# A gated attention and FP4 feed-forward layer: the down result turned by DMA in two 16-bit planes, with the load stage and the scores reworked

## What was changed

The result of the down product is no longer transposed by TensorE, save for the last batch. GpSimd copies the two 16-bit halves of yt's f32 words into two planes (split_y), four DMA transposes turn them (turn_y), and GpSimd joins the halves again in fin (join_y). The next batch's down product now waits for the scaled copy yt, not for the copy out of the transposed bank. The weights, Wo and the first x are transposed by DMA too, the weights in an interleaved order of rows; Wo is scaled and split first. State, action and the low part of action are f16 and not 32-bit, and the scores of the first query tile cover 128 columns, not 256. The normalised x goes to a tensor of its own, xq, so the next x is loaded earlier. For the last batch, ScalarE squares and applies tanh straight from PSUM, VectorE makes the low part of h, and x is loaded once for all tiles. The call lists of all engines are new; some up rescales move to ScalarE. The diff, cut to its core:

```diff
-        w_gu = sb("w_gu", [P, KT, 2 * INNER], F16)
-        wd = sb("wd", [P, STEPS, HID], F16)
-        wo_hi = sb("wo_hi", [P, KT, HID], F16)
-        wo_lo = sb("wo_lo", [P, KT, HID], F16)
+        w_all = sb("w_all", [P, STEPS, 3 * KT, P], F16)
+        wo16 = sb("wo16", [P, 2, KT, HID], F16)
         wsa_hi = sb("wsa_hi", [P, KT, 2 * RANK], F16)
...
+        y_planes = sb("y_planes", [P, KT, 2, SEQ], U16)
+        y_turn = sb("y_turn", [P, 2, TT, HID], U16)
+        xq = sb("xq", [P, TT, HID], F32)
         x16 = sb("x16", [P, 2, 2, KT, SEQ], F16)
-        state = sb("state", [2 * RANK, SEQ], F32R)
-        action = sb("action", [2 * RANK, SEQ], F32R)
-        a_lo = sb("a_lo", [2 * RANK, SEQ], F32R)
+        state = sb("state", [2 * RANK, SEQ], F16)
+        action = sb("action", [2 * RANK, SEQ], F16)
+        a_lo = sb("a_lo", [2 * RANK, SEQ], F16)
...
+                def turn_wo(t):
+                    sp.wait_ge(wolo_done, t + 1)
+                    dst = wo16[:, :, :, t * P:(t + 1) * P].rearrange("p a k n -> p (a k) n")
+                    sp.dma_start_transpose(dst, wo_parts[:, t, :, :].rearrange("p a h -> p (a h)"))\
+                      .then_inc(wo_turned, 16)
+                def turn_w(c):
+                    p = (c + 1) // 2
+                    sp.wait_ge(value_scaled, c + 1)
+                    sp.dma_start_transpose(w_all[:, c, :, :], values[:, p % 2, c - chunks(p)[0], :])\
+                      .then_inc(w_turned[c], 16)
+                def turn_y(k):
+                    sp.wait_ge(yp_done, 4 * (b - 1) + k + 1)
+                    wait(sp, ycopy_done, 4 * (b - 1))
+                    dst = y_turn[:, :, :, k * P:(k + 1) * P].rearrange("p a t n -> p (a t) n")
+                    sp.dma_start_transpose(dst, y_planes[:, k, :, :].rearrange("p a n -> p (a n)"))\
+                      .then_inc(y_turned[k], 16)
+                def load_last():
+                    sp.wait_ge(xn_done, 4 * BATCH)
+                    sp.dma_start(xn[:, :, :], x_v[BATCH - 1]).then_inc(xin_loaded, 16)
...
-            for t in range(TT):
-                pe.wait_ge(xn_done, t + 1)
-                for k in range(KT):
-                    last = nc.tensor.transpose(x0_bank[k][:, t * P:(t + 1) * P], xn[:, t, k * P:(k + 1) * P],
-                                               ident[:, :])
...
-            def fill(kind, c):
...
-                bank = fill_bank(kind, c)
-                home = values[:, (c // 2 if kind == "X" else c) % 2, :, :]
-                for n, (half, g) in enumerate(blocks):
-                    last = nc.tensor.transpose(bank[:, :].bitcast(F16)[:, n * P:(n + 1) * P],
-                                               home[:, half, g * P:(g + 1) * P], ident16[:, :])
...
-            for k in range(KT):
-                pe.wait_ge(xtlo_done, k + 1)
-                for t in range(KT):
-                    last = nc.tensor.transpose(wo_bank[k][:, t * P:(t + 1) * P],
-                                               att[:, t, k * P:(k + 1) * P], ident[:, :])
-                last.then_inc(wo_fill, 1)
...
-                        wait(pe, ycopy_done, 4 * (at - 1) + k + 1)
+                        wait(pe, yt_done[k], at)
...
-                        cols = max(2 * P, (n + 1) * P)
+                        cols = (n + 1) * P
...
+                up(1, 1)
                 aux_half(3, 0)
-                tokens_back(0)
-                up(1, 1)
+                up(1, 2)
                 aux_half(3, 1)
                 gate(1, 3)
-                tokens_back(1)
-                tokens_back(2)
-                gate(2, 0)
...
-                tokens_back(3)
...
+            def x_high(B, t):
+                if B >= BATCH:
+                    return
+                act.wait_ge(xn_done, 4 * B + t + 1)
+                wait(act, x_turned[t], 16 * B)
+                nc.scalar.activation(x_parts[:, t, 0, :], xq[:, t, :], ACT.Copy, scale=XSCALE).then_inc(xhi_done, 1)
+            def scale_values(c):
+                p = (c + 1) // 2
+                act.wait_ge(value_ready, p + 1)
+                own = values[:, p % 2, c - chunks(p)[0], :]
+                nc.scalar.activation(own, own, ACT.Copy, scale=VALUE).then_inc(value_scaled, 1)
...
-                nc.scalar.activation(state[0:RANK, :], bank[0:RANK, :], ACT.Copy).then_inc(sa_hi, 1)
-                nc.scalar.activation(action[0:RANK, :], bank[RANK:2 * RANK, :], ACT.Copy).then_inc(sa_hi, 1)
+                nc.scalar.activation(state[0:RANK, :], bank[0:RANK, :], ACT.Copy, scale=V_SCALE).then_inc(sa_hi, 1)
+                nc.scalar.activation(action[0:RANK, :], bank[RANK:2 * RANK, :], ACT.Copy, scale=V_SCALE).then_inc(sa_hi, 1)
...
+            def wo_scale(t):
+                act.wait_ge(w_scale_done, 1)
+                nc.scalar.activation(in_lanes(wo_scaled[:, t, :]), by_lanes(att[:, t, :]), ACT.Copy, scale=w_scale[:, 0:1])\
+                    .then_inc(wo_scaled_done, 1)
+            def wo_high(t):
+                act.wait_ge(wo_scaled_done, t + 1)
+                nc.scalar.activation(wo_parts[:, t, 0, :], wo_scaled[:, t, :], ACT.Copy).then_inc(wo_split, 1)
...
-                def copy_y(t):
-                    act.wait_ge(y_back, 4 * (b - 1) + t + 1)
-                    wait(act, stored[t], 16 * (b - 1))
-                    nc.scalar.activation(fin[:, t, :], y[t][:, :], ACT.Copy).then_inc(ycopy_done, 1)
...
+                def square_y(t):
+                    act.wait_ge(y_back, t + 1)
+                    wait(act, sq_done, 4 * (b - 1) + t)
+                    wait(act, msq_done, 8 * (b - 1))
+                    nc.scalar.activation(junk[:, :], y[t][:, :], ACT.Square, accum_out=ssq[:, t:t + 1])\
+                        .then_inc(sq_done, 1)
+                def tanh_y(t):
+                    act.wait_ge(r2_done, 4 * (b - 1) + t + 1)
+                    if t >= 2:
+                        act.wait_ge(fa_done, 4 * (b - 1) + t + 1)
+                    nc.scalar.activation(last_tanh(t), y[t][:, :], ACT.Tanh, scale=r2[:, t:t + 1]).then_inc(ytanh_done, 1)
+                def hidden_high(i):
+                    G = STEPS * b + i
+                    act.wait_ge(h_done, G + 1)
+                    act.wait_ge(down_done, 4 * (G - 2))
+                    act.wait_ge(hlo_done, G)
...
+                wait(dve, xlo_done, 4 * (B - 1) + t + 1)
+                nc.vector.tensor_scalar(in_lanes(xq[:, t, :]), by_lanes(xn[:, t, :]), mv[:, t, 0:1], rstd[:, t:t + 1],
+                                        ALU.subtract, ALU.mult).then_inc(xn_done, 1)
+            def x_low(B, t):
+                if B >= BATCH:
+                    return
+                dve.wait_ge(xhi_done, 4 * B + t + 1)
+                nc.vector.scalar_tensor_tensor(x_parts[:, t, 1, :], xq[:, t, :], XSCALE, x_parts[:, t, 0, :],
+                                               ALU.mult, ALU.subtract).then_inc(xlo_done, 1)
...
             def state_action_low(B, bank):
                 dve.wait_ge(sa_hi, 2 * B + 2)
-                nc.vector.tensor_tensor(state[RANK:2 * RANK, :], bank[0:RANK, :], state[0:RANK, :].bitcast(F32),
-                                        ALU.subtract).then_inc(sa_lo, 1)
-                nc.vector.tensor_tensor(a_lo[0:RANK, :], bank[RANK:2 * RANK, :], action[0:RANK, :].bitcast(F32),
-                                        ALU.subtract).then_inc(sa_lo, 1)
...
+                def half_y(t):
+                    k = 4 * (b - 1) + t
+                    dst = fin[:, t, :]
+                    dve.wait_ge(stored[t], 16 * (b - 1))
+                    if t < 2:
+                        dve.wait_ge(ytanh_done, k + 1)
+                        dve.wait_ge(r2s_done, k + 1)
+                        nc.vector.scalar_tensor_tensor(dst, y[t][:, :], r2s[:, t:t + 1], att[:, t, :], ALU.mult,
+                                                       ALU.mult).then_inc(fa_done, 1)
+                    else:
+                        dve.wait_ge(sq_done, k + 1)
+                        nc.vector.tensor_tensor(dst, y[t][:, :], att[:, t, :], ALU.mult).then_inc(fa_done, 1)
...
+                def hidden_low(i):
+                    G = STEPS * b + i
+                    dve.wait_ge(hhi_done, G + 1)
+                    nc.vector.tensor_tensor(h_lo[:, h_slot(G), :], h32[:, G % 2, :], h_hi[:, h_slot(G), :],
+                                            ALU.subtract).then_inc(hlo_done, 1)
...
+                def split_y(k):
+                    pool.wait_ge(yt_done[k], b)
+                    wait(pool, y_turned[k], 16 * (b - 1))
+                    src = yt[:, k, :].bitcast(U16).rearrange("p (n a) -> p a n", a=2)
+                    nc.gpsimd.tensor_copy(y_planes[:, k, 0, :], src[:, 0, :])
+                    nc.gpsimd.tensor_copy(y_planes[:, k, 1, :], src[:, 1, :]).then_inc(yp_done, 1)
+                def join_y(t):
+                    for k in range(KT):
+                        pool.wait_ge(y_turned[k], 16 * b)
```

(285 more changed lines are left out.)

1289 lines of the change are left out of this document (594 added, 695 removed).

## What the kernel has to compute

```
x                      # [16, 512, 512] f32
xn = layernorm(x)
# attention branch, per batch
state, action = xn @ Ws, xn @ Wa            # rank 64
weights = softmax(causal(state @ action.T / 8))
s = (weights @ xn) @ Wo.T + bo
# feed-forward branch: 4-bit weights, one scale for each group of 128
gate, up = split(xn @ w_gu.T)               # 2 x 1408
h = silu(gate) * up
y = h @ w_down.T
g = silu(y / sqrt(mean(y * y) + 1e-6))
out = x + s * g
```

## Where the time went without the edit

| | before |
|---|---|
| median of 3 runs | 1368.07 us (1367.92 to 1368.28) |
| profiled execution, own time | 1367.83 us |
| its span | 1366.0 us |
| TensorE (PE) busy | 1309.8 us, 96% |
| VectorE (DVE) busy | 1124.2 us, 82% |
| ScalarE (ACT) busy | 1026.1 us, 75% |
| GpSimd (POOL) busy | 593.2 us, 43% |
| mean granted TensorE clock | 0.993 |

### Profiler output for the unedited kernel

One profiled execution on the slowest core, in us unless ns is written; L12 is line 12 of the kernel. 1 busy time (PEld: TensorE's weight loads), 2 busy tenths in 40 slices (PEclk: granted clock), 3 DMA queues, 4 the chain that ended last, 5 costly groups with the idle time before them and its releaser, 6 DMA issues. The chain is left out here.

```text
span 1366.0 us, 19311 instructions
## 1 busy us (share of the span) xinstructions
PE 1309.8 (96%) x6307; PEld 608.7 (45%) x6307; DVE 1124.2 (82%) x1875; ACT 1026.1 (75%) x1820; POOL 593.2 (43%) x848
## 2 busy tenths in 40 slices
PE   3899999999999999999999999999999999999994
PEld 3344444444444444444444444444444444444442
DVE  6897897978879787887978789797887979788686
ACT  3577877778777787877778787777878778787775
POOL 2033443536445363544536344453534436354343
PEclk9999999999999999999999999999999999999998
DMA  3103031220413223032221303132140312303112
GB/s 110 33 11 70 22 68 55 67 77 22 98 46 62 60 54 90 22 68 69 67 63 35 108 22 69 54 75 69 25 118 23 69 54 59 86 22 85 29 37 84
DMA packets 138529, 80.48 MB, mean 59 GB/s; under 512 B 112687, under 2 KB 113210, under 8 KB 138430
## 3 DMA queue, kind: packets, MB, share of 16 engines
q1 hardware_dynamic: 133998, 77.92, 22.2%
q10 hardware_dynamic: 4432, 1.34, 0.4%
HBM read 36.24 MB, written 16.78 MB: 39 GB/s over the span
## 5 line engine op out<-in xcount | busy, mean ns | idle before, releaser
L438 PE MATMUL ring<-x,w_gu 128*128 128x512 f16 x2816 | 735.4, 380 | 15.6 <-DVE ring L1406 11.6
L944 ACT ACTIVATE ring<-ring,ratio 128x512 f32<-128x512 f32 x528 | 349.8, 663 | 191.2 <-PE ring L438 188.8
L1406 DVE TENSOR_SCALAR ring<-ring,ratio 128x512 f32<-128x512 f32 x528 | 397.4, 754 | 84.8 <-PE ring L438 81.3
L438 PEld LDWEIGHTS ring<-x,w_gu 128*128 128x128 f16 x2816 | 258.9, 98 | 349.9 <-DVE ring L1406 51.9
L1770 POOL CAST h_hi<-h 128x512 f16<-128x512 f32 x176 | 122.7, 697 | 587.1 <-DVE h L1429 587.1
L966 ACT ACTIVATE y<-y,ratio_d 128x512 f32<-128x512 f32 x480 | 307.4, 661 | 20.1 <-PE y L464 18.9
L463 PE MATMUL y<-h_hi,wd 128*128 128x512 f16 x704 | 266.8, 379 | 2.8 <-POOL h_lo L1772 2.8
L464 PE MATMUL y<-h_lo,wd 128*128 128x512 f16 x704 | 266.8, 379 | 0.0
L1772 POOL TENSOR_TENSOR h_lo<-h,h_hi 128x512 f16<-128x512 f32 x176 | 208.0, 1182 | 14.1
L527 PE MATMUL aux<-wo_hi,x 128*128 128x512 f16 x512 | 153.6, 382 | 0.0
L1429 DVE SCALAR_TENSOR_TENSOR h<-ring,sc_h,th 128x512 f32<-128x512 f32 x176 | 130.8, 743 | 20.2 <-PE ring L438 19.6
(11 more groups left out here) (144 smaller groups left out, 1322.2 us busy)
## 6 DMA issues: line engine op xcount, KB each, us to landing
fin<-in_L_attn_x_dram SPq DMA_DIRECT2D x64, 256.0 KB, 2.9
out_dram<-fin SPq DMA_DIRECT2D x64, 256.0 KB, 2.4
xn<-in_L_attn_x_dram SPq DMA_DIRECT2D x15, 1024.0 KB, 5.5
xn<-in_L_attn_x_dram SPq DMA_DIRECT2D x4, 256.0 KB, 5.8
att<-in_L_attn_Wo_dram SPq DMA_DIRECT2D x1, 1024.0 KB, 9.8
pt<-p_parts SPq DMA_TRANSPOSE x64, 2.8
x<-x_parts SPq DMA_TRANSPOSE x60, 3.1
fin<-_ffn_gate_up_packed_dram ACTq DMA_DIRECT2D x2, 352.0 KB, 6.4
```

The source lines that it names most:

```text
L438: last = nc.tensor.matmul(bank[:, :], w_gu[:, k, o:o + P], x16[:, parity, part, k, :], start=(k == 0 and part == 0), stop=(part == 1), ski ...
L944: nc.scalar.activation(bank[:, :], bank[:, :], ACT.Copy, scale=ratio[:, G % STEPS, k:k + 1])\
L1406: nc.vector.tensor_scalar(bank[:, :], bank[:, :], ratio[:, n, k:k + 1], None, ALU.mult)\
```

## A guess before measuring

TensorE, 96% busy, was taken to bound the kernel. Removed work of 26 (transposes), 13 (scores), 6 (load stage) and 4 us (tail), with 7 us of waits added, gave 1368 - 49 + 7 = 1326 us, range 1310 to 1345.

## On the chip

Faster: a run takes 4.2% less time than it did.

| | before | after |
|---|---|---|
| median | 1367.99 us (1367.40 to 1368.28) | 1310.65 us (1308.79 to 1311.55) |
| profiled execution, own time | 1367.83 us | 1311.55 us |
| its span | 1366.0 us | 1309.7 us |

The changed kernel takes 0.958 of the time (95% interval 0.9569 to 0.9591), 57.3 us less; 1326 us had been predicted, with a range of 1310 to 1345.

The account below looks back on a forecast made before the run.

Parts of the forecast that it names:

- the transposes of the down result: In fifteen batches, sixteen transposes leave TensorE, holding it about 1.75 us per batch: 26 us less.
- The scores: Score tiles with f16 operands, shorter weight loads, fewer first-tile columns: 0.2 us less for each of 64 tiles, 13 us.
- The 7 us allowed for new waits: TensorE waits added by sixteen GpSimd copies per batch, ahead of h_lo and sharing memory with VectorE: 7 us more in all.
- The load stage: From 20 to 40 us, transposes of weights, x and Wo leave TensorE, VectorE's unpacking stays: 6 us less.
- The tail: In the last 26 us, squares and tanh straight from PSUM shorten the chain: 4 us less.

## Review

### Why the prediction was right in direction and range, and which terms missed

The time fell by 57.3 us where 42 had been predicted. The range of 1310 to 1345 us held by 0.65 us, and one of the four runs, at 1308.79, lies below it; that it held at all is in part luck, as two terms were 13 us too large and two others 26 us too small. The main cause of the 57.3 us is time taken off TensorE, which is 96% busy in both kernels. The largest piece is the transposes of the down result. The prediction said that sixteen of them hold TensorE for 1.75 us in each of fifteen batches, 26 us in all, and that this comes off one for one. With the same number of idle transposes put into the changed kernel it took 26.4 us more, and its batches grew from 78.19 to 79.94 us. This term was right, and GpSimd's copies in their place cost nothing that shows: with half of the sixteen left out the kernel took 1311.02 us against 1310.65.

The scores were sized four times too large: 13 us predicted, 3.2 us measured with the 32-bit scores put back alone. The step that failed took the distance from the start of the first 32-bit product to the start of the next unit, 0.67 us, as the tile's price. A 32-bit product's row starts about 0.17 us before the columns ahead of it are through, and the last 0.2 us of that distance belonged to no column of the tile: with f16 scores and the old order of calls the same gap stands behind it (0.26 us from the mask product's start to the next unit, 0.25 with 32-bit scores, and 0.11 in the changed kernel). The columns alone, 256 fewer in a batch, are 0.1 us at the measured 0.216 us per 512. TensorE's weight loads for these products took 188 ns before and 98 after; the whole step from 32-bit to f16 bought 0.23 us in a batch, columns included, so most of the shorter loads was hidden. The Trainium skill, "TensorE: Matmul & The Clock Gate", section "Weight-path perf modes — Fast Weight Load (FWL) and DoubleRow", says that the fast way of loading weights is not for FP32; the two durations agree with that.

The 7 us allowed for new waits had the wrong sign. Waits of TensorE fell from 1.3 to 0.5 us in each batch, some 12 us in fifteen, of which about 2 belong to the 32-bit scores. The step that failed took more work on GpSimd (43 to 60% busy) and less slack on VectorE as a cost, and did not look for the waits that the old order of calls had. In each of batches 1 to 15 VectorE's product with the attention result took 1.74 us instead of 0.74, beside a sum by GpSimd, and TensorE lost 0.75 us to waits for the two rescales behind it. All four kernels with the old order of calls show both in batches 1 to 15, with the down result turned by TensorE or by DMA; with the new order the profile counts 1.3 to 1.8 us of waits for VectorE's rescales in the whole span, against 11.6 before; so this part of the gain is the new order's, as far as traces show it, since no run moved that product alone. The kernel with the old order in batches 1 to 15 and the down result turned by TensorE took 1356.07 us, 45.4 more than the changed kernel, though the transposes account for 26.4 of them. The order has to fit the path, though: with the down result turned by DMA and the old order the kernel took 1429.59 us, and turned by TensorE with the new order 1368.60, where ScalarE's four copies out of the y banks delay gate rescales by 2.0 us of TensorE's time per batch.

The load stage was put at 6 us; together with batch 0 it won about 15, read from the start of the same score product in batch 1, less the 2.7 us that one batch gained. The first product with x starts at 31.1 us instead of 32.4, which is 1.3 us. (The first gate product starts 3.9 us earlier, but 2.6 of them are the twelve state and action products, which now stand behind it.) The fourteen weight fills inside batch 0 are gone from TensorE; putting idle ones back cost 5.7 us. The other 8 us are a remainder. In part they are waits: from 60 to 80 us TensorE was busy for 17.97 us before and 19.73 after, and from 40 to 100 us for 54.1 and 57.4. The rest stays open. The step that failed counted the stretch from 20 to 40 us alone, and not the fills and waits in batch 0 behind it.

The tail was put at 4 us and won 1. The step that failed took ScalarE's squares and tanh as what sets the length of that chain. Before, one copy by ScalarE (0.49 us) stood at its head, and then it alternated between ScalarE's tanh and VectorE's products, at 2.3 us for each tile (tanh at 1355.88, 1358.21 and 1360.54 us). It still does after, at 2.2 to 2.3 us (1298.91, 1301.21 and 1303.39). From VectorE's timeline after (start us, length us), with the idle time ahead in brackets:

```profile
1299.78 0.74 DVE L1587 SCALAR_TENSOR_TENSOR fin<-y,r2s,att 128x512 f32<-128x512 f32 x1
1300.44 0.68 DVE L1591 TENSOR_TENSOR fin<-y,att 128x512 f32<-128x512 f32 x1
1301.04 0.68 DVE L1598 SCALAR_TENSOR_TENSOR fin<-prob,fin 128x512 f32<-128x512 f32 x1
1302.01 0.69 DVE L1598 SCALAR_TENSOR_TENSOR fin<-th,fin 128x512 f32<-128x512 f32 x1 [0.29 <-ACT th L1059]
1302.62 0.68 DVE L1591 TENSOR_TENSOR fin<-y,att 128x512 f32<-128x512 f32 x1
```

The tanh of the third and of the fourth tile wait for VectorE's products with the attention result (1300.44 and 1302.62), so the copies are gone, but the order of VectorE's calls keeps the chain as long for each tile as it was. No run tried the tail by itself.

The terms as measured: transposes 26.4, scores 3.2, other waits of batches 1 to 15 some 10, load stage and batch 0 some 15, tail 1; together about 56 of the 57.3 us. Against the prediction's terms, the scores came 10 us short and the tail 3, while load stage and waits gave 9 and 17 more. That is 13 of the 15 us by which the prediction lay above the time.

### What to carry to other kernels

Where one engine is busy for 96% of the span, work taken off it is worth its time and can be priced before the rewrite: put idle copies of it in once more and see what they cost. Price a short instruction by what its neighbours leave of the distance between starts, not by that distance alone: a row of another type may start while the one ahead still streams. Read where the bounding engine waits before a change, and what stands in front of what it waits for; here one slowed product on VectorE, in every batch, cost 0.75 us of TensorE's time. When a change moves work between engines that run in fixed order, the lists of calls have to fit it; with lists made for the other path, one kernel here was 62 us slower than the one before and the other no faster.

### What the runs showed of the hardware

Transposes of 128 x 128 in f32 followed each other on TensorE at 0.109 us (four in 0.44), while their rows show 273 ns each; eight in f16 took about 0.44 us, 0.055 each. VectorE's subtract and multiply over 128 x 512 f32 rose from 538 to 817 ns when source and result were walked in another order of columns and the result went to a tensor of its own.

The Trainium skill, "SBUF — State Buffer", section "Terms", says that VectorE and GpSimd share a pair of ports, which one of them holds for a whole instruction while the other is blocked. The traces agree in part: VectorE's product of fin with r2s and att, from SBUF, took a mean of 1047 ns before, among them one of 1.74 us in each of 15 batches, as beside GpSimd's sum at 1300.9 us, and 791 ns after, though GpSimd was busier. With half of the 16-bit copies left out it took 791 ns too, so these copies were not what held it up.
